# Attention and graph layer on eight cores: fc_t in one transfer, short columns and first fp heads on ScalarE's DMA queue

## What was changed

The whole of fc_t comes in one transfer of 512 KB, second on SyncE's queue, with one semaphore instead of two; both halves of the score weights wait for it. The short columns at the head of `vecs` (14 KB) and the first two heads of fp (128 KB) move to ScalarE's queue, behind its half of x. The long rows of `vecs` (128 KB) are issued behind the four adjacency transfers instead of ahead of them. The order of work on TensorE and VectorE stays as it is.

```diff
-        fc_loaded, fp_loaded = ([sem(f"{name}_loaded{i}") for i in range(2)] for name in ("fc", "fp"))
+        fc_loaded, fp_loaded = sem("fc_loaded"), [sem(f"fp_loaded{i}") for i in range(2)]
...
         @blk.sync
         def _(sp):
             load_x(sp, 0)
-            sp.dma_start(vecs[:, 0:VEC_FIRST], vecs_in[:, 0:VEC_FIRST]).then_inc(vecs_loaded[0], 16)
             fc_cols, fp_cols = (buf.rearrange("p h d -> p (h d)") for buf in (fc_t, fp))
-            sp.dma_start(half(fc_cols, 0), half(fc_t_in, 0)).then_inc(fc_loaded[0], 16)
-            sp.dma_start(fp_cols[:, 0:2 * D], fp_in[:, 0:2 * D]).then_inc(fp_loaded[0], 16)
-            sp.dma_start(half(fc_cols, 1), half(fc_t_in, 1)).then_inc(fc_loaded[1], 16)
+            sp.dma_start(fc_cols, fc_t_in).then_inc(fc_loaded, 16)
             sp.dma_start(fp_cols[:, 2 * D:], fp_in[:, 2 * D:]).then_inc(fp_loaded[1], 16)
-            sp.dma_start(vecs[:, VEC_FIRST + P:], vecs_in[:, VEC_FIRST:]).then_inc(vecs_loaded[1], 16)
             for i in range(T // 2):
                 sp.dma_start(adj_t[:, 2 * i:2 * i + 2, :], adj_t_in[:, 2 * i:2 * i + 2, :]).then_inc(adj_loaded[i], 16)
+            sp.dma_start(vecs[:, VEC_FIRST + P:], vecs_in[:, VEC_FIRST:]).then_inc(vecs_loaded[1], 16)
...
             def score_weights(part):
-                pe.wait_ge(fc_loaded[part], 16)
+                pe.wait_ge(fc_loaded, 16)
...
             load_x(act, 1)
+            act.dma_start(vecs[:, 0:VEC_FIRST], vecs_in[:, 0:VEC_FIRST]).then_inc(vecs_loaded[0], 16)
+            act.dma_start(fp[:, 0:2, :].rearrange("p h d -> p (h d)"), fp_in[:, 0:2 * D]).then_inc(fp_loaded[0], 16)
```

## The computation

```python
def _L0_gnn_ref(feats, adj_mat, fc_w, fc_b, q_w, q_b, k_w, k_b, fp_w, fp_b):   # 8 heads of 128, 1024 nodes
    feat_proj = (feats @ fc_w + fc_b).reshape(bs, n, HEADS, dim).transpose(0, 2, 1, 3)
    q = feat_proj @ q_w + q_b
    k = feat_proj @ k_w + k_b
    logits = q + jnp.swapaxes(k, -1, -2)
    masked = logits + (1.0 - adj_mat[:, None]) * NEG
    masked = jax.nn.leaky_relu(masked, negative_slope=0.01)
    attn = jax.nn.softmax(masked, axis=-1)
    out = attn @ feat_proj
    out = out.transpose(0, 2, 1, 3).reshape(bs, n, HEADS * dim)
    return jax.nn.sigmoid(out @ fp_w + fp_b + feats)

h = jnp.maximum(_layernorm(x, axis=-1), 0.0)
x = x + _L0_gnn_ref(h, adj, ...)
h = jnp.maximum(_layernorm(x, axis=-1), 0.0)
x = x + _L1_gnn_ref(h, adj, ...)    # convolution, distance kernel over all pairs, GRU gates
```

## Baseline

| | us |
|---|---|
| time before, median of 3 runs | 201.34 |
| the three runs | 201.14, 201.34, 230.96 |
| span of the profiled execution (slowest core, 6) | 199.5 |
| spans of the eight cores | 198.5 to 199.5 |
| TensorE matmul busy | 193.5 (97%) |
| VectorE busy | 171.3 (86%) |
| ScalarE busy | 70.6 (35%) |
| DMA moved | 12.78 MB |
| granted TensorE clock | 1.000 on this core, 0.995 to 1.000 on all |

### One profiled run, no edit

One profiled execution on the slowest core, in us unless ns is written; L12 is line 12 of the kernel. 1 busy time (PEld: TensorE's weight loads), 2 busy tenths in 40 slices (PEclk: granted clock), 3 DMA queues, 4 the chain that ended last, 5 costly groups with the idle time before them and its releaser, 6 DMA issues.

```text
span 199.5 us, 3893 instructions; the slowest of 8 cores (198.5 to 199.5 us)
## 1 busy us (share of the span) xinstructions
PE 193.5 (97%) x1559; PEld 186.4 (93%) x1559; DVE 171.3 (86%) x343; ACT 70.6 (35%) x161; POOL 13.3 (7%) x23
## 2 busy tenths in 40 slices
PE   7899999999999999999999999999999999999992
PEld 7899899999999999999999999999999899887892
DVE  0936599999999999999999997867788799999585
ACT  2508290400400304140040040003755894963441
POOL 1150000400000000000000042001111000000000
PEclk9999999999999999999999999999999999999999
DMA  5999449404030120300400000000120011000003
GB/s 149 234 325 333 156 78 335 180 3 105 0 108 0 57 52 0 108 0 0 110 0 0 3 0 0 3 0 0 24 33 14 8 20 15 3 0 0 0 0 105
DMA packets 8304, 12.78 MB, mean 64 GB/s; under 512 B 5152, under 2 KB 5984, under 8 KB 7648
## 3 DMA queue, kind: packets, MB, share of 16 engines
q1 hardware_dynamic: 8064, 12.26, 20.9%
q10 hardware_dynamic: 224, 0.30, 0.4%
HBM read 11.47 MB, written 0.56 MB: 60 GB/s over the span
## 4 chain that ended last, share of the span: by engine, by line
PE 93%; DMA 4%; SPq 1%; issue 0%; DVE 0%; ACT 0%
PE banks L563 58%; PE banks L611 9%; PE banks L663 5%; PE banks L681 4%; DMA fc_t<-in_fc_t 4%; PE banks L725 2%; PE banks L652 2%; PE banks L474 1%; PE banks L475 1%; PE banks L476 1%; PE banks L455 1%; PE banks L461 1%; PE banks L486 1%; PE banks L588 1%; PE banks L581 1%; PE banks L449 1%
## 5 line engine op out<-in xcount | busy, mean ns | idle before, releaser
L563 PE MATMUL banks<-values,ring 128*128 128x129 f32 x1024 | 116.2, 275 | 0.1
L563 PEld LDWEIGHTS banks<-values,ring 128*128 128x128 f32 x1024 | 115.2, 192 | 0.3 <-issue 0.2
L1042 DVE SCALAR_TENSOR_TENSOR ring<-r_row,p_col,adj_t 128x1024 f32<-128x1024 f32 (+2 forms) x72 | 70.6, 1043 | 3.7 <-PE banks L563 3.5
L789 ACT ACTIVATE values<-banks,v_scale 128x128 f32<-128x128 f32 x48 | 13.0, 381 | 31.3 <-PE banks L476 31.3
L1065 DVE SCALAR_TENSOR_TENSOR y<-banks,rden,y 128x128 f32<-128x128 f32 x64 | 17.6, 343 | 0.4
L1042 DVE SCALAR_TENSOR_TENSOR ring<-banks,p_col,adj_t 128x512 f32<-128x512 f32 (+1 forms) x17 | 10.9, 712 | 2.7 <-DMA adj_t<-in_adj_t 2.2
L731 ACT ACTIVATE values<-v_col 128x8 f32<-128x8 f32 x8 | 1.4, 212 | 32.7 <-PE banks L476 32.1
L1166 DVE TENSOR_TENSOR ring<-ring,adj_t 128x1024 f32<-128x1024 f32 x8 | 9.8, 1220 | 0.5 <-ACT ring L909 0.5
L731 ACT ACTIVATE kern_hi_tiles<-ring 128x1024 fp32r<-128x1024 f32 x8 | 8.5, 1060 | 4.3 <-DVE ring L1166 4.2
L1175 DVE TENSOR_TENSOR kern_lo_tiles<-ring,kern_hi_tiles 128x1024 fp32r<-128x1024 f32 x8 | 9.8, 1220 | 0.0
L611 PE MATMUL banks<-conv_hi 128*128 128x256 f32 (+1 forms) x34 | 8.4, 285 | 0.0
(11 more groups left out here) (218 smaller groups left out, 270.1 us busy)
## 6 DMA issues: line engine op xcount, KB each, us to landing
adj_t<-in_adj_t SPq DMA_DIRECT2D x4, 1024.0 KB, 14.4
r_row<-r_rows SPq DMA_DIRECT2D x7, 512.0 KB, 4.9
layer<-in_raw SPq DMA_DIRECT2D x1, 1472.0 KB, 11.1
fc_t<-in_fc_t SPq DMA_DIRECT2D x2, 256.0 KB, 6.3
out_t<-ring SPq DMA_DIRECT2D x4, 128.0 KB, 1.8
fp<-in_fp SPq DMA_DIRECT2D x1, 384.0 KB, 8.6
late<-in_late SPq DMA_DIRECT2D x1, 368.0 KB, 11.6
ring<-x_blocks SPq DMA_DIRECT2D x16, 20.0 KB, 1.9
```

The costliest lines, as they stand in the source:

```text
L563: last = pe.matmul(o_block(j, i), block(scores, first + i), values[h % 4][:, t, :], start=(t == 0 and i % 3 == 0), stop=(t == T - 1), skip ...
L789: act.activation(values[h % 4][:, t, 0:D], slot_b[:, (2 * i + h % 2) * D:(2 * i + h % 2 + 1) * D], ACT.Copy, scale=v_scale[:, t, h:h + 1]) ...
L1042: last = dve.scalar_tensor_tensor(out=ring[:, tile_slot(j, t), span], in0=rows[:, span.start - cols.start:span.stop - cols.start], scalar= ...
```

## Forecast, written ahead of the run

TensorE was taken to bound the kernel nearly throughout, with 93% of the chain. fc_t landing at L puts the scores at about L + 3.4, 0.6 us earlier to 0.7 later, carried one to one: 201.2 us, range 200.2 to 202.4.

## Timing with the edit

The kernel now needs 2.8% more time.

| | before | changed |
|---|---|---|
| median of the runs, us | 201.2 | 206.67 |
| lowest and highest of the changed kernel, us | | 206.16 to 207.62 |
| ratio, with its 95% interval | | 1.0277 (1.0234 to 1.0321) |
| span of the profiled execution (slowest core), us | 199.5 | 204.8 |
| spans of the eight cores, us | 198.5 to 199.5 | 200.2 to 204.8 |

What follows compares the result with a forecast made beforehand.

Steps and rivals of the forecast that it cites:

- the estimate: Landing of the whole fc_t on SyncE's queue: 7.5 to 8.8 us, most likely 8.1.
- The sum: From fc_t's landing L to the scores, L + 1.98 + 1.39; scores start 0.6 us earlier to 0.7 us later.
- the halves' arrivals: Landings of fc_t's two halves before the change, taken as 1.7 to 3.2 us apart, with 128 KB of fp between.
- the terms: For fc_t's landing: first half's 6.9, issue some 0.45 us sooner, 1 to 2 us for 256 KB more.
- The estimate that the scores start 3.4 us after fc_t has landed: TensorE's start: 1.98 us of work formerly hidden before the second half's arrival, plus 1.39; earlier only if fc_t lands under 8.2.
- the way to slower: Queues share engines: fc_t lands no sooner than 10.1, scores start at 13.5, 203.3 us; slower by over 2%: 0.02.
- A shift at the scores: TensorE is full from the scores on, so a shift there reaches the kernel's end one to one.
- The adjacency: Lands somewhat sooner, worth nothing: VectorE's 1.17 us wait ends at 21.93, TensorE takes its first tile only at 24.11.
- The long rows behind the adjacency: VectorE first reads them behind the second job, after they land.

## Afterwards

### Why the prediction was wrong

The forecast was 201.2 us, within 200.2 and 202.4, and no change over 2%. Measured were 206.67 us against 201.2, 2.8% slower.

**Main cause.** The first two heads of fp (128 KB) were put on ScalarE's DMA queue, behind x and the short columns, while SyncE's queue held fc_t in rows of 4 KB, fp in rows of 3 KB and the adjacency in rows of 8 KB. They landed 8.3 to 10.3 us after their issue, where they had taken 4.8 to 6.2 us. TensorE, which goes through its work in program order, waited up to 2.95 us for them, and on the slower cores its clock then stood at half for 6 us and more. With that one transfer put back on SyncE's queue, and all else of the change kept, the kernel took 201.3 us, 1.0007 of the kernel before.

**The step that failed: only fc_t was timed.** The prediction followed fc_t and took the heads of fp to be there when TensorE came to them. fc_t itself behaved: the estimate was a landing at 7.5 to 8.8 us, most likely 8.1, and it landed at 7.3 to 8.5, at 8.0 on the slowest core. The sum had a slip there that did no harm: the halves' arrivals before lay about 1 to 3.2 us apart over the eight cores, not 1.7 to 3.2, and the terms add up to under 8.6, not 8.8. On seven of the eight cores the score weights then waited 0.2 to 0.5 us for the short columns, which the prediction had not followed either. The estimate that the scores start 3.4 us after fc_t has landed is borne out by the kernel with fp back on SyncE's queue: it went from the first score weights at 8.55 to the scores at 11.68, 3.1 us, a little less than estimated. Only in the changed kernel another transfer ended the wait.

**What was missing for it: how two queues share the engines.** The prediction named "the transfers of the other queue share the engines" as the way to slower, but made fc_t its victim and put 203.3 us to it. The victim is the queue with the small rows. From 7 to 9 us, with fp's rows under way, the slowest core of the changed kernel moved 129 packets of SyncE's queue and 134 of ScalarE's, but 0.51 MB against 0.10. With fc_t in four pieces, rows of 1 KB, and all else of the change kept, it was 250 packets against 258 from 4 to 6 us, and 0.23 MB against 0.12; the heads of fp were then down at 6.8 to 9.4 us and nothing waited for them. With the kernel before and only the columns and the heads of fp moved to ScalarE's queue, fc_t in halves with rows of 2 KB, the heads took 7.1 to 7.8 us and the kernel 201.28. So neither the queue move nor the whole fc_t costs anything by itself. Together they do: columns and fp are 256 small rows, and on a queue level in packets they take turns with the other queue's large ones. That last kernel also kept the long rows of `vecs` ahead of the adjacency. In the changed kernel the last of fp's rows on the slowest core, 5 packets from 10 to 12 us, stood beside the adjacency's rows of 8 KB, so the place of the long rows may have a share in the loss; no run takes that apart. With the heads of fp back on SyncE's queue it costs nothing: that kernel has it, at 201.3 us. The Trainium skill, "DMA: Bandwidth & Descriptors", section "Queues, rings and completion order", has each DMA engine take its queues in turn, a packet at a time, and both issuing engines' queues on the same sixteen engines; it puts a packet at about 9 to 17 descriptors. The packet counts of this trace agree with the turns, and they count each row as a packet.

The other explanation, that the loss comes from ScalarE's queue by itself or from a fixed share of bytes, is ruled out by the same two runs. What is not settled is why the last rows of fp lag by so much more on some cores: on three of them the heads came 2.1 to 2.6 us behind the rest of fp, which was issued next to them, and on core 3 only 0.1.

**The second step that failed: a wait was priced at its own length.** The sum moved the start of the scores and kept every duration around and behind it. On the slowest core the scores ended at 19.33 us instead of 13.76, 5.57 later. Of that, 3.1 us are not waiting at all. From the first value weights to the end of the scores that core needed 7.37 us at a granted clock of 0.50; the same work took 4.28 us in the kernel that kept TensorE busy with eight useless products ahead of the wait, where the clock stayed at 1.00. The remaining 2.5 us are the late landing. The two whole kernels say the same: 206.67 us changed, 203.53 with the useless products, 201.1 before. The Trainium skill, "TensorE: Matmul & The Clock Gate", section "What's actually happening", has the array either at 1.2 or at 2.4 GHz and nothing between; the stretches here show 0.50 and 1.00, with other values only in stretches in which it changed.

The length of the wait does not tell which core loses its clock. In the changed kernel core 6 waited 1.07 us for fp, behind 0.42 for the columns, and lost it, while core 4 waited 1.41 and kept it; with fc_t in rows of 1 KB one core waited 1.96 us and lost it, and another waited 2.42 and kept it.

**The steps that held.** A shift at the scores was carried to the end one to one: from the end of the scores to the end of the span there are 185.7 us before (13.76 to 199.5), 185.5 in the changed kernel (19.33 to 204.8), 185.5 with fp back on SyncE's queue (13.90 to 199.4). The adjacency gave nothing, as forecast: on the slowest core of the changed kernel VectorE does not wait for it, on the slowest before its longest wait was 1.17 us, and the kernel with fp back on SyncE's queue is level with the one before. The long rows behind the adjacency, down by 23.6 us on every core, kept nobody waiting: VectorE reads them first at 70.6 us on the slowest core.

### What to carry to other kernels

When transfers move to a second queue, list for each what the other queue holds beside it and in what row size: in these traces a queue of small rows next to one of large rows got as many packets and so few bytes, and its transfers landed late. Follow every input of the engine that sets the end in its program order, not only the one that ended the wait before. And where a change opens a gap on a busy TensorE, price the work behind it at half clock too: on the slowest core here the slow clock cost 3.1 us, more than the wait of 2.38.

### What the runs showed of the hardware that was not expected

- A transfer's time depended on the rows of the other queue, with its own rows unchanged: 128 KB on ScalarE's queue took 5.1 to 7.7 us beside 1 KB rows of fc_t and 8.3 to 10.3 beside 4 KB rows. Beside 2 KB rows, with the long rows of `vecs` ahead of the adjacency, it took 7.1 to 7.8.
- 14 KB in 128 rows of 112 bytes took 6.3 to 7.5 us beside the large rows, and 3.1 to 4.3 us on SyncE's queue ahead of them.
- A wait of 1.07 us (behind one of 0.42) was followed by half clock, and one of 2.42 us on another core, in another kernel, was not.
- 1.95 us of useless products ahead of a wait made the kernel faster, 203.53 us instead of 206.67, by keeping the clock at 1.00.
